# Packed attention weights on the load queue, gate sums moved, and a last down product by column halves

**Profiler page.** How to read it: one execution, slowest core, us unless ns; L and a number is a source line. 1 busy time by engine, 2 the same in 40 slices (tenths; PEclk the granted TensorE clock), 3 DMA queues, 4 the chain that set the end, 5 groups by cost and what they waited for, 6 DMA issues and landing times.

```text
span 1708.3 us, 23249 instructions; the slowest of 8 cores (1696.6 to 1708.3 us)
## 1 busy us (share of the span) xinstructions
PE 1478.0 (87%) x7235; PEld 692.9 (41%) x7286; DVE 843.3 (49%) x1287; ACT 732.4 (43%) x854; POOL 167.9 (10%) x490
## 2 busy tenths in 40 slices
PE   0201676679999999999999999999999999999997
PEld 0100233234444444444444444444444444444443
DVE  1565667624444445455454444555455555555431
ACT  0563566523443344434444444444444443434421
POOL 0000011101111111110110011111111111010000
PEclk9999888989999999999999999999999999999999
DMA  8857499723334433333333444444334433344411
GB/s 235 276 187 255 156 269 309 232 80 77 76 81 84 85 77 73 77 86 79 82 89 90 90 92 92 93 94 92 74 87 90 80 85 87 85 87 89 82 44 49
DMA packets 306439, 194.27 MB, mean 114 GB/s; under 512 B 280720, under 2 KB 280720, under 8 KB 301584
## 3 DMA queue, kind: packets, MB, share of 16 engines
q1 hardware_dynamic: 303056, 191.74, 45.0%
q0 software_dynamic: 3264, 1.05, 0.6%
HBM read 108.59 MB, written 17.30 MB: 74 GB/s over the span
## 4 chain that ended last, share of the span: by engine, by line
PE 81%; issue 5%; DMA 5%; DVE 3%; ACT 2%; SPq 1%; DVEq 1%; POOL 0%; POOLq 0%; ACTq 0%
PE pb L508 26%; PE pb L492 25%; PE pb L494 25%; PE pb L419 2%; PE pb L462 2%; DMA sraw<-wu 2%; PE pb L444 1%; DMA kv<-wd 1%; DMA sraw<-wg 1%; DVEq L702 1%; SPq L1062 1%; DMA sraw<-wd 1%; PE pb L474 1%; ACT wu L863 1%; DVE wu L703 1%
## 5 line engine op out<-in xcount | busy, mean ns | idle before, releaser
L492 PE MATMUL pb<-wg8x,xqT_sb 128*128 128x512 fp8e4 x2048 | 784.6, 383 | 27.4 <-DVE wu L703 21.3
L494 PE MATMUL pb<-wu,xqT_sb 128*128 128x512 fp8e4 x2048 | 784.1, 383 | 0.0
L508 PE MATMUL pb<-wd,hqT_a 128*128 128x512 fp8e4 x1984 | 447.3, 383 | 25.8 <-DVE wd L703 18.5
L651 DVE SCALAR_TENSOR_TENSOR h_sb<-pb,small,g_sb 128x512 f32<-128x512 f32 x256 | 192.1, 750 | 424.4 <-ACT g_sb L833 424.3
L833 ACT ACTIVATE g_sb<-pb,small 128x512 f32<-128x512 f32 x256 | 175.5, 686 | 488.6 <-PE pb L494 488.2
L492 PEld LDWEIGHTS pb<-wg8x,xqT_sb 128*128 128x128 bf16 x2048 | 202.1, 99 | 269.4 <-issue 40.4
L508 PEld LDWEIGHTS pb<-wd,hqT_a 128*128 128x128 bf16 x1984 | 194.2, 99 | 258.6 <-issue 35.3
L494 PEld LDWEIGHTS pb<-wu,xqT_sb 128*128 128x128 bf16 x2048 | 202.1, 99 | 237.8 <-issue 8.6
L654 DVE TENSOR_REDUCE small<-h_sb 128x1 f32<-128x512 f32 x256 | 175.6, 686 | 27.2 <-DVE h_sb L651 0.5
L840 ACT ACTIVATE hq<-h_sb,small 128x2048 int16<-128x2048 f32 x64 | 127.3, 1990 | 4.7 <-POOL small L966 4.7
L672 DVE SCALAR_TENSOR_TENSOR x_sb<-pb,small,x_sb 128x1024 f32<-128x1024 f32 x31 | 39.8, 1284 | 168.1 <-PE pb L508 168.1
(11 more groups left out here) (123 smaller groups left out, 1021.6 us busy)
## 6 DMA issues: line engine op xcount, KB each, us to landing
x_sb<-x SPq DMA_DIRECT2D x64, 512.0 KB, 4.3
sraw<-wd SPq DMA_DIRECT2D x44, 512.0 KB, 7.9
sraw<-wu SPq DMA_DIRECT2D x18, 1024.0 KB, 12.8
y<-x_sb SPq DMA_DIRECT2D x31, 512.0 KB, 3.4
sraw<-wg SPq DMA_DIRECT2D x12, 1024.0 KB, 22.8
kv<-wd SPq DMA_DIRECT2D x20, 512.0 KB, 5.6
wg8x<-wg SPq DMA_DIRECT2D x4, 1024.0 KB, 17.8
x_sb<-wu SPq DMA_DIRECT2D x1, 1024.0 KB, 31.5
```

The costliest lines, as they stand in the source:

```text
L492: e.matmul(pb[n % 2][:, 0:512], xqT[t % 2][:, k * 128:(k + 1) * 128], wg8x[:, w0:w0 + 512], start=(k == 0), stop=(k == 7))
L494: inst = e.matmul(pb[n % 2][:, 512:1024], xqT[t % 2][:, k * 128:(k + 1) * 128], wu8[:, w0:w0 + 512], start=(k == 0), stop=(k == 7))
L508: inst = e.matmul(pb[2][:, half * 512:(half + 1) * 512], hqT(j)[:, k * 128:(k + 1) * 128], wd8[:, k * D + half * 512: k * D + (half + 1) * ...
L651: e.scalar_tensor_tensor(hc, pb[n % 2][:, 512:1024], c1u[t % 2], g_s[n % 2], ALU.mult, ALU.mult).then_inc(sem["st"], 1)
```

**Starting point.**

- time, median of 3 runs: 1705.48 us (1704.39 to 1816.15)
- profiled execution, time: 1709.88 us
- its span, slowest core (core 6): 1708.3 us
- spans of the 8 cores: 1696.6 to 1708.3 us
- PE / DVE / ACT / POOL busy: 1478.0 / 843.3 / 732.4 / 167.9 us
- PE busy, first four of 40 slices (42.7 us each): 0, 2, 0, 1 tenths
- PE busy, slices 10 to 39: 9 tenths
- read from HBM / written: 108.59 MB / 17.30 MB

**Task.**

```python
def _act_quant(x):                      # per row
    scale = 127.0 / jnp.clip(jnp.max(jnp.abs(x), axis=-1, keepdims=True), 1e-05)
    return jnp.clip(jnp.round(x * scale), -128.0, 127.0) / scale
def _weight_quant(w):                   # one scale per matrix
    scale = 1.0 / jnp.clip(jnp.mean(jnp.abs(w)), 1e-05)
    return jnp.clip(jnp.round(w * scale), -1.0, 1.0) / scale
def _bitlinear(x, w):
    return jnp.einsum('bsi,oi->bso', _act_quant(x), _weight_quant(w))

x = x + attn(_layernorm(x), Wq, Wk, Wv, Wo)     # one head, d_k = 128, causal
n = _layernorm(x)
x = x + _bitlinear(silu(_bitlinear(n, w_gate)) * _bitlinear(n, w_up), w_down)   # 1024 -> 4096 -> 1024
```

**Patch.** The four attention matrices are packed on the host into two arrays of 128 x 2048 f32 (1 MiB each). They go by the load queue, right after the first x tile and the two constants, into buffers T1 and T2, and three VectorE copies cast them to bf16 after the first tile's norm statistics. GpSimd issues no DMA any more. The sums of gate pieces are hung elsewhere: four in iteration -2, six in iteration -1, six in the list "w"; in "w" five gate pieces are rounded ahead of the first up sum, where two were. The store of the first residual tile (`x1s`) moves from the front of the load queue to the start of iteration 0. The last tile's down product runs over all 32 k for the first 512 columns, then for the other 512, with output and store by these halves, and its transposed input has a buffer of its own. All other work stays as it was.

```diff
@@ -66,15 +66,18 @@
 def _plan():
     def put(it, s, *items):
         WORK.setdefault((it, s), []).extend(items)
-    put(-3, "d3", ("ga", 0), ("ga", 1))
-    for i, s in enumerate(("c1", "c3", "c4", "c5", "c7", "d1", "d2", "d3")):
-        put(-2, s, ("ga", 2 + i))
-    for i, s in enumerate(("c1", "c3", "c5", "c7", "d0", "d1")):
-        put(-1, s, ("ga", 10 + i))
+    for i, sl in enumerate(("c3", "c7", "d1", "d3")):
+        put(-2, sl, ("ga", i))
+    for i, sl in enumerate(("c3", "c5", "c6", "c7", "d1", "d3")):
+        put(-1, sl, ("ga", 4 + i))
+    for i in range(10, 16):
+        put(-1, "w", ("ga", i))
     put(-1, "w", ("gt", 0))
-    for i in range(8):
-        put(-1, "w", ("gq", 2 * i), ("gq", 2 * i + 1), ("ua", i))
-    for i in range(8, 16):
+    for i in range(5):
+        put(-1, "w", ("gq", i))
+    for i in range(11):
+        put(-1, "w", ("gq", 5 + i), ("ua", i))
+    for i in range(11, 16):
         put(-1, "w", ("ua", i))
     put(-1, "w", ("ut", 0), ("uq", 0), ("uq", 1))
     for k in range(7):
...
@@ -162,10 +165,7 @@
     nc = bass.Bass("TRN2", target_bir_lowering=False)
 
     x_d = nc.dram_tensor("x", [4096, D], F32, kind="ExternalInput").ap()
-    wq_d = nc.dram_tensor("wq", [D, DK], F32, kind="ExternalInput").ap()
-    wk_d = nc.dram_tensor("wk", [D, DK], F32, kind="ExternalInput").ap()
-    wv_d = nc.dram_tensor("wv", [D, DK], F32, kind="ExternalInput").ap()
-    wo_d = nc.dram_tensor("wo", [DK, D], F32, kind="ExternalInput").ap()
+    wa_d = nc.dram_tensor("wa", [2, 128, 2048], F32, kind="ExternalInput").ap()
     wg_d = nc.dram_tensor("wg", [16, 128, 2048], F32, kind="ExternalInput").ap()
     wu_d = nc.dram_tensor("wu", [16, 128, 2048], F32, kind="ExternalInput").ap()
     wd_d = nc.dram_tensor("wd", [32, 128, 1024], F32, kind="ExternalInput").ap()
@@ -270,7 +270,7 @@
         return kv[:, c:c + 129]
 
     def hqT(t):
-        return hqT_b if t == 1 else hqT_a
+        return hqT_b if t in (1, NT - 1) else hqT_a
 
     def place(s):
         if s[0] == "G":
@@ -411,7 +411,7 @@
             else:
                 e.wait_ge(sem["lt"], 16 * (t - 4))
             if t == 0:
-                e.wait_ge(sem["attnw"], 64)
+                e.wait_ge(sem["wacast"], 3)
             if t == 4:
                 e.wait_ge(sem["wscale"], 3)
             acc_free()
@@ -509,6 +509,19 @@
                                     wd8[:, k * D + half * 512: k * D + (half + 1) * 512],
                                     start=(k == 0), stop=(k == 31))
             if q == 3:
+                inst.then_inc(sem["dn"], 1)
+
+        def down_last():
+            j = NT - 1
+            acc_free()
+            e.wait_ge(sem["ht0"], 16 * NT)
+            for half in range(2):
+                for k in range(32):
+                    if half == 0 and k == 16:
+                        e.wait_ge(sem["ht1"], 16 * NT)
+                    inst = e.matmul(pb[2][:, half * 512:(half + 1) * 512], hqT(j)[:, k * 128:(k + 1) * 128],
+                                    wd8[:, k * D + half * 512: k * D + (half + 1) * 512],
+                                    start=(k == 0), stop=(k == 31))
                 inst.then_inc(sem["dn"], 1)
 
         def total(m, out):
@@ -566,13 +579,19 @@
             if it == -1:
                 total(0, pb[1][:, 0:1])
                 total(1, pb[1][:, 512:513])
-        for q in range(4):
-            down(NT - 1, q)
+        down_last()
 
     def vector_prog(e):
         e.memset(ones, 1.0).then_inc(sem["ones"], 1)
         for j in range(16):
             e.memset(vt(j)[:, 128:129], 1.0)
+
+        def cast_attention_weights():
+            e.wait_ge(sem["wa0"], 16)
+            e.tensor_copy(wqkv[:, 0:2048], place("T1")).then_inc(sem["wacast"], 1)
+            e.wait_ge(sem["wa1"], 16)
+            e.tensor_copy(wqkv[:, 2048:3072], place("T2")[:, 0:1024]).then_inc(sem["wacast"], 1)
+            e.tensor_copy(wo_sb, place("T2")[:, 1024:2048]).then_inc(sem["wacast"], 1)
 
         def norm_stats(t):
             p = t % 2
@@ -745,6 +764,8 @@
                         x_to_bf16(at)
                     if has_l:
                         norm_stats(lt)
+                    if it == -3:
+                        cast_attention_weights()
                 elif s == "d2" and ("p", qt) in TR:
                     evacuate(("p", qt), [(PT[0][:, 0:128 * (qt + 1)], trb[:, 0:128 * (qt + 1)])])
                 elif s == "d3":
@@ -762,7 +783,12 @@
         output(NT - 2)
         h_to_bf16(NT - 1, 0)
         h_to_bf16(NT - 1, 1)
-        output(NT - 1)
+        e.wait_ge(sem["cs"], NT)
+        for half in range(2):
+            e.wait_ge(sem["dn"], NT + half)
+            xo = x1b(NT - 1)[:, 512 * half:512 * (half + 1)]
+            e.scalar_tensor_tensor(xo, pb[2][:, 512 * half:512 * (half + 1)], c2[(NT - 1) % 4], xo,
+                                   ALU.mult, ALU.add).then_inc(sem["yout"], 1)
 
     def scalar_prog(e):
         def layer_norm(t):
@@ -902,10 +928,6 @@
         h_round(NT - 1, 1)
 
     def gpsimd_prog(e):
-        for z, src in enumerate((wq_d, wk_d, wv_d)):
-            e.dma_start(out=wqkv.rearrange("p (c m) -> p c m", c=8)[:, :, 128 * z:128 * (z + 1)],
-                        in_=src.rearrange("(c p) m -> p c m", p=128)).then_inc(sem["attnw"], 16)
-        e.dma_start(out=wo_sb, in_=wo_d).then_inc(sem["attnw"], 16)
         e.memset(mhalf, -0.5)
         e.memset(mone, -1.0)
         e.drain()
@@ -1025,6 +1047,8 @@
             pred = load_pred(kind, i)
             if pred is not None:
                 wait_done(*pred)
+            if kind == "ua" and w_at(kind, i) in ("T1", "T2"):
+                e.wait_ge(sem["wacast"], 1 if w_at(kind, i) == "T1" else 3)
             if kind[0] == "g":
                 src = wg_d[i]
             elif kind[0] == "u":
@@ -1056,7 +1080,7 @@
 
         def h_transpose(t, half):
             e.wait_ge(sem["hb"], 2 * t + half + 1)
-            if t >= 2:
+            if 2 <= t < NT - 1:
                 e.wait_ge(sem["dn"], t)
             cols = slice(2048 * half, 2048 * (half + 1))
             e.dma_start_transpose(out=hqT(t)[:, cols].rearrange("p (c m) -> p c m", c=16),
@@ -1096,19 +1120,18 @@
         x_load(0)
         e.dma_start(out=ident, in_=ident_d).then_inc(sem["const"], 16)
         e.dma_start(out=mask, in_=mask_d).then_inc(sem["const"], 16)
-        load(*loads[0])
+        e.dma_start(out=place("T1"), in_=wa_d[0]).then_inc(sem["wa0"], 16)
+        e.dma_start(out=place("T2"), in_=wa_d[1]).then_inc(sem["wa1"], 16)
         x_load(1)
-        load(*loads[1])
-        load(*loads[2])
+        for n in range(4):
+            load(*loads[n])
         x_reload(0)
-        for n in range(3, 7):
+        for n in range(4, 7):
             load(*loads[n])
         x_load(2)
         for n in range(7, 19):
             load(*loads[n])
         x_load(3)
-        e.wait_ge(sem["x1add"], 1)
-        e.dma_start(out=x1s_d, in_=x1b(0)).then_inc(sem["spill"], 16)
         sent = 19
 
         def loads_up_to(n, sent):
@@ -1122,6 +1145,9 @@
             lt, qt, at = it + 3, it + 2, it + 1
             for s in SLOTS:
                 c = int(s[1])
+                if s == "c0" and it == 0:
+                    e.wait_ge(sem["x1add"], 1)
+                    e.dma_start(out=x1s_d, in_=x1b(0)).then_inc(sem["spill"], 16)
                 if s == "c0" and it + 4 < NT:
                     x_load(it + 4)
                 elif s in ("c1", "c2") and it >= 1:
@@ -1150,9 +1176,13 @@
         store(NT - 2)
         h_transpose(NT - 1, 0)
         h_transpose(NT - 1, 1)
-        store(NT - 1)
+        for half in range(2):
+            e.wait_ge(sem["yout"], NT + half)
+            cols = slice(512 * half, 512 * (half + 1))
+            e.dma_start(out=y_d[(NT - 1) * 128:NT * 128, cols],
+                        in_=x1b(NT - 1)[:, cols]).then_inc(sem["yst1"], 16)
         e.wait_ge(sem["yst0"], 16 * 11)
-        e.wait_ge(sem["yst1"], 16 * 11)
+        e.wait_ge(sem["yst1"], 16 * 12)
         e.wait_ge(sem["yst2"], 16 * 10)
 
     blk = stack.enter_context(nc.Block())
@@ -1169,10 +1199,11 @@
            L0_ffn_w_gate, L0_ffn_w_up, L0_ffn_w_down):
     x = np.ascontiguousarray(np.asarray(L0_attn_x, dtype=np.float32))
     assert x.shape == (8, 4096, 1024)
-    wq = np.ascontiguousarray(np.asarray(L0_attn_Wq, dtype=np.float32))
-    wk = np.ascontiguousarray(np.asarray(L0_attn_Wk, dtype=np.float32))
-    wv = np.ascontiguousarray(np.asarray(L0_attn_Wv, dtype=np.float32))
-    wo = np.ascontiguousarray(np.asarray(L0_attn_Wo, dtype=np.float32))
+    wqkv = np.stack([np.asarray(w, dtype=np.float32).reshape(8, 128, DK)
+                     for w in (L0_attn_Wq, L0_attn_Wk, L0_attn_Wv)], axis=2)
+    wqkv = wqkv.transpose(1, 0, 2, 3).reshape(128, 8 * 3 * DK)
+    wa = np.concatenate([wqkv, np.asarray(L0_attn_Wo, dtype=np.float32)], axis=1)
+    wa = np.ascontiguousarray(wa.reshape(128, 2, 2048).transpose(1, 0, 2))
 
     def pieces(w):
 
@@ -1186,7 +1217,7 @@
```

(6 more changed lines are left out.)

**Forecast.** Loads and the two whole-matrix scales were taken to bound the time ahead of the steady part, DMA the up pieces after it. Gains of 17 + 4 + 1 = 22 us gave 1683 us, range 1673 to 1693.

**Outcome.** The edit saved 1.3% of the run time.

The changed kernel takes 1683.01 us (median), the kernel before 1705.68 us; the ratio is 0.9867 with a 95% interval of [0.9845, 0.9889]. That is faster, by 1.1 to 1.6%, and so within 2%. The profiled execution took 1683.79 us with a span of 1682.2 us on its slowest core (core 4).

A forecast was written before the change was run, and what follows sets the result against it.

The forecast's parts named there:

- The term for the wait at GpSimd: Ahead of the steady part: without GpSimd's wait behind the weights' DMAs, gate rounding starts near 74 us, not 91.41: 17 us.
- Its reason: In the prologue: the load queue stands behind the first norm, with seven gate pieces out and nine not.
- The rounding order: Behind the gate scale: without up sums between five roundings, 12.5 us to the first reused buffer, not 16.5: 4 us.
- That everything behind only shifts: After the first reused buffer: up pieces are DMA-bound at share 0.99, so both earlier gains reach the end.
- The tail: At the kernel's end: the last output of 1.28 us and the last store are halved, saving about 1 us.
- The transpose buffer of its own: In the last tile: gives nothing, since VectorE still casts after the output of tile 30.
- The strongest objection: In the prologue: packed weights land no sooner, gate pieces later, six sums wait behind: about 1715 us; no separate chance given.

**Why the prediction was right.**

The prediction was 1683 us in a range of 1673 to 1693, and the kernel took 1683.01 us against 1705.68 before. The time and the terms were right; part of the mechanism behind the largest term was not.

**The main cause.** The attention weights no longer move as 0.3 KB packets on a second queue beside a load queue full of packets of some 6.5 KB. In the kernel before, the last of them landed at about 42.3 us, and the first norm (GpSimd's arithmetic stood behind its own DMAs) and the first projection stood behind that. With the four matrices put back as they were and all else as changed, the kernel took 1702.13 us, 0.9978 of the kernel before where the whole change gives 0.9867, so this part brings 19 to 20 of the 23 us, the other parts being there. With the packed matrices on the old queue, cast in the DMA, it took 1683.22 us; with the unpacked ones on the load queue it took 1686.60 us. Either half of the move is nearly enough by itself: what cost the time was small packets on one queue while another was full of large ones.

**The term for the wait at GpSimd, 17 us.** It said that gate rounding would start near 74 us instead of 91.41, since 21 MB of loads would run without a stop and end at about 70 us. Rounding started at 72.61 us, 18.8 us sooner, and the last gate piece landed at about 68.6 us. The number was right.

**Its reason, half right.** The prediction laid the loss to the load queue, which stood behind the norm with nine gate pieces still to go. With that stop taken away but the unpacked weights on GpSimd's queue, by issuing the old DMAs after the first norm (norm arithmetic at 7.10 us, loads without a pause, all else as changed), the kernel took 1735.13 us, 29 us more than before the change: the weights then landed at about 81 us and the first projection waited 68.7 us for them. Between 13 and 45 us of that run the two queues moved 1492 and 1450 packets, but 9.81 and 0.37 MB. In the kernel before, they moved 1029 and 1032 packets from 8 to 30 us, and 204 and 1367 from 30 to 38 us, when the load queue, held behind the norm, ran dry: its stop was what let the weights through. The Trainium skill (DMA: Bandwidth & Descriptors, Queues, rings and completion order) states that an engine goes round its queues by packets. By that rule the counts agree, one for one while both queues have work. What cost the time was the late prologue behind the weights (the norms, projections and attention of the first tiles): with the weights put back alone, rounding started at 92.71 us, and the last four gate sums on VectorE had no wait for a load. What the prediction had right is that without this the loads set the gate scale: the last gate sum of the changed kernel waited 3.98 us for its piece.

**A step that was left out.** The prediction put no price on moving the gate sums out of the prologue; it only feared the six behind it. With the sums back in their old slots and the weights early, gate rounding started at 79.38 us instead of 72.61, and the kernel took 1691.51 us: without this move the forecast would have been 8 to 9 us too low. With a sum in nearly every slot of the prologue, its steps wait in program order for pieces that have not landed. With the weights late, the move brought nothing (rounding at 92.71 us with it, 91.41 in the kernel before). So the two parts aren't a plain sum: at the gate scale, early weights bring 12.0 us with the sums in old slots (91.41 to 79.38) and 20.1 us with the sums moved (92.71 to 72.61).

**The rounding order, 4 us.** The forecast was 12.5 us from the start of rounding to the first reused up load instead of 16.5; it was 12.4. With the old order back it was 16.5 again and the kernel took 1687.56 us.

**That everything behind only shifts.** It does: the time less the moment of that first up load is 1597 to 1598 us in seven of the eight kernels measured, in a spread of 53 us of that moment, and 1599.7 in the eighth. In single executions it runs from 1594.7 to 1600.4 us, so a part of that agreement is luck.

**The tail, 1 us.** From the start of the last down product to the end it is 1.26 us less, by the trace alone. The transpose buffer of its own gave nothing, as forecast: TensorE waited 7.30 us for the transposed input with and without it, since the cast ahead of it still follows the output of the tile before.

**The strongest objection** was that the weights, sharing the DMA engines, would land no sooner than before, with about 1715 us, a time for which it gave no working. They were cast by 15.85 us. Ahead of the loads on the same queue they weren't held up by them, and even when they were not packed they were cast by 18.25 us.

**What to carry to other kernels.**

Where a small transfer that much else waits for goes out beside a deep queue of large loads, look at the bytes per packet of each queue: give it large packets, or put it at the head of the same queue, before anything is done about the waits behind it. A wait that looks like lost load time may be what lets a starved transfer finish, so undo it alone only after asking what it lets through. Sums of loaded pieces that stand in the program order of a latency chain bind that chain to the loads; put behind the chain, as here, they leave the chain free, and once the loads are the later of the two only the sum of the last piece (2.29 us) still stands behind them.

**What the hardware showed that was not expected.**

- The attention weights (1.05 MB in bf16, behind the cast) in 0.3 KB packets on GpSimd's queue took from 8.7 to 81 us beside a full load queue, 41 us beside one that ran dry between 30 and 38 us, and 18 us in 2.4 KB packets. On the load queue itself (2 MiB in f32), three of the four matrices in rows of 512 bytes, they were landed and cast at 18.25 us, against 15.85 us for packed ones.
- GpSimd's first arithmetic, behind a drain in the program, came as its last DMA landed and no sooner: at 42.75 us with that landing at 42.3 (4.40 + 37.9), and at 19.71 us with a landing at 19.35 (2.85 + 16.5).
- A load queue with much ahead in it takes new DMAs only slowly: in the changed kernel nine loads of 1 MiB that wait for no semaphore took 24.59 us to be issued, from 12.07 us on; in the kernel before, with the queue empty at that point, nine took 5.75 us.
